# One f32 one-hot per tile in four slots, transposed through a strided bf16 view, in an edge-attention loop

### What is the reference?

```python
query = Q[j]                       # j = dst, i = src
key = K[i]
value = V[i]
scores = jnp.sum(query * key, axis=-1) / math.sqrt(d_k) + bias
alpha = graph_softmax(scores, j, num_nodes)
weighted = (alpha[..., None] * value).reshape(-1, DIM)
attn_out = jax.ops.segment_sum(weighted, j, num_segments=num_nodes)
...
out = jax.ops.segment_sum(x[src] + x[dst] + edge_attr, dst, num_segments=x.shape[0])
```

### Which lines change?

The bf16 one-hot `ahead` and the semaphore `s_ahead` are gone. `into` has four slots instead of two, one for each `g`, and is built by `match` two groups ahead, after `scores` and before `weigh`. TensorE transposes the upper bf16 half of each f32 element of it (a view with a stride of two elements). ScalarE copies the transposed one-hot after the exponential instead of before it, TensorE issues `query` ahead of `turn`, and the counts of `s_half` are moved by two for the two added slots.

```diff
-                    into = ph.sb("into", [P, 2, G, P])
-                    ahead = ph.sb("ahead", [P, 2, G, P], BF16)
+                    into = ph.sb("into", [P, 4, G, P])
...
+                    halves_of = into[:, :, :, :].rearrange("p a j n -> p (a j n)").bitcast(BF16).rearrange(
+                        "p (a j n t) -> p a j n t", a=4, j=G, t=2)
...
-                                        sp.wait_ge(s_half, 4 * v + g + 1)
+                                        sp.wait_ge(s_half, 4 * v + g + 3)
...
-                            def match_ahead(w, base, v, g):
-
-                                h, k = g % 2, 4 * v + g
-                                dve.wait_ge(s_t, k + 1)
...
-                            def match_into(w, base, v, g):
-
-                                h, k = g % 2, 4 * v + g
+                            def match(w, base, v, g):
+
+                                k = 4 * v + g
                                 dve.wait_ge(s_half, k + 1)
                                 for j in range(G):
-                                    last = dve.tensor_scalar(into[:, h, j, :], nodes[:, :], starts[:, bass.ds(w, 1)],
-                                                             dst_f[:, bass.ds(base + h * G + j, 1)], ALU.add, ALU.is_equal)
+                                    last = dve.tensor_scalar(into[:, g, j, :], nodes[:, :], starts[:, bass.ds(w, 1)],
+                                                             dst_f[:, bass.ds(base + (g % 2) * G + j, 1)], ALU.add, ALU.is_equal)
                                 last.then_inc(s_into, 1)
...
                                     for g in range(4):
+                                        scores(nexts[g // 2], v, g)
                                         if g < 2:
-                                            match_ahead(w, bases[1], v, g + 2)
+                                            match(w, bases[1], v, g + 2)
                                         else:
-                                            match_ahead(w_next, nexts[0], v + 1, g - 2)
-                                        scores(nexts[g // 2], v, g)
-                                        if g < 3:
-                                            match_into(w, bases[(g + 1) // 2], v, g + 1)
-                                        else:
-                                            match_into(w_next, nexts[0], v + 1, 0)
+                                            match(w_next, nexts[0], v + 1, g - 2)
                                         weigh(v, g)
...
-                                        copy_turned(v + (g + 2) // 4, (g + 2) % 4)
                                         act.wait_ge(s_score, SC * k + SC)
-                                        act.wait_ge(s_half, k + 1)
+                                        act.wait_ge(s_half, k + 3)
...
+                                        copy_turned(v + (g + 2) // 4, (g + 2) % 4)
...
-                            pe.sem_inc(s_half, 2)
+                            pe.sem_inc(s_half, 4)
...
-                                pe.wait_ge(s_ahead, k + 1)
+                                pe.wait_ge(s_into, 4 * v + g + 1)
                                 for j in range(G):
-                                    last = nc.tensor.transpose(t_ps[:, h, j * P:(j + 1) * P], ahead[:, h, j, :], ident16[:, :])
+                                    last = nc.tensor.transpose(t_ps[:, g % 2, j * P:(j + 1) * P], halves_of[:, g, j, :, 1], ident16[:, :])
...
-                                        pe.wait_ge(s_tc, 4 * v + g + 1)
+                                        query(w if g < 3 else w_next, v + (g + 1) // 4, (g + 1) % 4)
                                         turn(v + (g + 2) // 4, (g + 2) % 4)
-                                        query(w if g < 3 else w_next, v + (g + 1) // 4, (g + 1) % 4)
                                         h, k = g % 2, 4 * v + g
-                                        pe.wait_ge(s_into, k + 1)
```

More of the change, by code:

```diff
@@ L2085, in attend @@
                         ph.sem(n) for n in ("s_ld", "s_init", "s_idx", "s_seen", "s_ea_go"))
-                    s_into, s_ahead, s_t, s_tc, s_q, s_prod, s_score, s_exp, s_m, s_half, s_free, s_sum_st = (
-                        ph.sem(n) for n in ("s_into", "s_ahead", "s_turned_ps", "s_turned", "s_query", "s_prod", "s_score",
+                    s_into, s_t, s_tc, s_q, s_prod, s_score, s_exp, s_m, s_half, s_free, s_sum_st = (
+                        ph.sem(n) for n in ("s_into", "s_turned_ps", "s_turned", "s_query", "s_prod", "s_score",
                                             "s_exp", "s_weighted", "s_half_done", "s_acc_free", "s_sums_stored"))
-                    s_seen_dve = ph.sem("s_seen_dve")
                     s_rows = [ph.sem(f"s_rows{g}") for g in range(4)]
@@ L2158, in next_idx @@
                                 dve.tensor_copy(idx[:, g * G:(g + 1) * G], src_i[:, bass.ds(base + (g % 2) * G, G)]).then_inc(s_idx, 1)
-                            def match_ahead(w, base, v, g):
-                                h, k = g % 2, 4 * v + g
-                                dve.wait_ge(s_t, k + 1)
-                                for j in range(G):
-                                    last = dve.tensor_scalar(ahead[:, h, j, :], nodes[:, :], starts[:, bass.ds(w, 1)],
-                                                             dst_f[:, bass.ds(base + h * G + j, 1)], ALU.add, ALU.is_equal)
-                                last.then_inc(s_ahead, 1)
-                            def match_into(w, base, v, g):
-                                h, k = g % 2, 4 * v + g
+                            def match(w, base, v, g):
+                                k = 4 * v + g
                                 dve.wait_ge(s_half, k + 1)
                                 for j in range(G):
-                                    last = dve.tensor_scalar(into[:, h, j, :], nodes[:, :], starts[:, bass.ds(w, 1)],
-                                                             dst_f[:, bass.ds(base + h * G + j, 1)], ALU.add, ALU.is_equal)
+                                    last = dve.tensor_scalar(into[:, g, j, :], nodes[:, :], starts[:, bass.ds(w, 1)],
+                                                             dst_f[:, bass.ds(base + (g % 2) * G + j, 1)], ALU.add, ALU.is_equal)
                                 last.then_inc(s_into, 1)
@@ L2210, in _ @@
                             for g in range(2):
-                                match_ahead(0, start_lo, 0, g)
-                            match_into(0, start_lo, 0, 0)
+                                match(0, start_lo, 0, g)
                             with dve.Fori(0, NW) as w:
@@ L2254, in _ @@
                                         k = 4 * v + g
-                                        copy_turned(v + (g + 2) // 4, (g + 2) % 4)
                                         act.wait_ge(s_score, SC * k + SC)
-                                        act.wait_ge(s_half, k + 1)
+                                        act.wait_ge(s_half, k + 3)
                                         act.activation(values[:, g % 2, :, F:F + H2], score[:, g % 2].rearrange("p (j h) -> p j h", h=H2),
                                                        ACT.Exp).then_inc(s_exp, 1)
-                                act.wait_ge(s_half, 4 * end + 2)
+                                        copy_turned(v + (g + 2) // 4, (g + 2) % 4)
+                                act.wait_ge(s_half, 4 * end + 4)
                                 act.copy(attn[:, bass.ds(w, 1), :].squeeze(1), acc[:, 0:F + H2])
@@ L2311, in _ @@
                                         for j in range(G):
-                                            last = nc.tensor.matmul(acc[:, 0:2 * F + H2], into[:, h, j, :], values[:, h, j, :],
+                                            last = nc.tensor.matmul(acc[:, 0:2 * F + H2], into[:, g, j, :], values[:, h, j, :],
                                                                     start=False, stop=True, skip_group_check=True)
```

### What does the profiler show before the change?

How to read it: one execution, slowest core, us unless ns; L and a number is a source line. 1 busy time by engine, 2 the same in 40 slices (tenths; PEclk the granted TensorE clock), 3 DMA queues, 4 the chain that set the end, 5 groups by cost and what they waited for, 6 DMA issues and landing times. The chain is left out here.

```text
span 2933.7 us, 64637 instructions
## 1 busy us (share of the span) xinstructions
PE 2221.5 (76%) x13926; PEld 1708.7 (58%) x13927; DVE 2084.9 (71%) x7874; ACT 631.3 (22%) x1180; POOL 1791.4 (61%) x1855
## 2 busy tenths in 40 slices
PE   0398888989898888986799566767667676676748
PEld 0255555555555555555799455656666666566647
DVE  6577777777777777757466677777777777777755
ACT  0323233333323233331000111111111111111110
POOL 0377777777777777740001177777777777777732
PEclk9999999999999999995899555555555555555558
DMA  1245454545545454542100133333333333333330
GB/s 42 73 127 143 128 143 128 143 130 144 143 128 143 127 142 130 145 98 58 31 1 1 35 78 82 81 81 82 81 83 81 80 83 81 82 81 81 82 46 12
DMA packets 425527, 268.63 MB, mean 92 GB/s; under 512 B 334085, under 2 KB 375924, under 8 KB 425460
## 3 DMA queue, kind: packets, MB, share of 16 engines
q0 software_dynamic: 71040, 176.52, 23.9%
q1 hardware_dynamic: 284434, 49.42, 8.9%
q10 hardware_dynamic: 69986, 41.88, 4.7%
HBM read 231.16 MB, written 15.97 MB: 84 GB/s over the span
## 5 line engine op out<-in xcount | busy, mean ns | idle before, releaser
L875 POOL DMA_INDIRECT edges_rows<-table,edges_idx x888 | 872.3, 982 | 306.7 <-issue 222.1
L2118 POOL DMA_INDIRECT all_arena<-table_kv,edges_idx x888 | 855.5, 963 | 272.6 <-issue 256.4
L2312 PE MATMUL edges_acc<-edges_values,edges_into 128*128 128x136 f32 x1776 | 511.6, 461 | 258.5 <-DVE edges_values L2200 229.4
L2312 PEld LDWEIGHTS edges_acc<-edges_values,edges_into 128*128 128x128 f32 x1776 | 416.8, 329 | 305.8 <-DVE edges_values L2200 280.8
L1053 PE MATMUL edges_radial_ps<-edges_rows,edges_into_w 128*128 x1776 | 459.8, 395 | 93.9 <-SPq L892 74.2
L962 DVE TENSOR_SCALAR edges_cell<-first_ramp,first_strip_key,first_key 128x400 bf16<-128x400 f16 x1184 | 453.4, 383 | 0.0
L1053 PEld LDWEIGHTS edges_radial_ps<-edges_rows,edges_into_w 128*128 128x128 f32 x1776 | 318.9, 190 | 218.8 <-issue 178.6
L2165 DVE TENSOR_SCALAR edges_ahead<-edges_nodes,edges_starts,all_arena 128x128 bf16<-128x128 f32 x894 | 262.0, 362 | 175.1 <-issue 175.1
L961 DVE TENSOR_SCALAR edges_low<-first_places,first_src_low 128x128 bf16<-128x128 bf16 x1184 | 336.7, 284 | 0.0
L2246 ACT COPY edges_into_t<-edges_t_ps 128x384 bf16<-128x384 bf16 x298 | 142.5, 478 | 872.0 <-PE edges_t_ps L2280 862.0
L967 DVE TENSOR_SCALAR edges_into_w<-first_nodes,first_dst_f,first_weight 128x128 f32<-128x128 f32 x888 | 277.6, 370 | 0.0
(11 more groups left out here) (355 smaller groups left out, 2563.4 us busy)
## 6 DMA issues: line engine op xcount, KB each, us to landing
edges_values<-in_edge_attr SPq DMA_DIRECT2D x888, 32.0 KB
all_arena<-all_arena ACTq DMA_DIRECT2D x50, 400.0 KB
edges_rows<-table,edges_idx POOLq DMA_INDIRECT x888
all_arena<-table_kv,edges_idx POOLq DMA_INDIRECT x888
edges_attr<-in_edge_attr ACTq DMA_DIRECT2D x51, 256.0 KB
edges_bias<-bias_kept SPq DMA_DIRECT2D x296, 12.0 KB
bias_kept<-edges_bias_out ACTq DMA_DIRECT2D x52, 64.0 KB
radial<-edges_radial_out ACTq DMA_DIRECT2D x25, 130.0 KB
```

The source lines that it names most:

```text
L875: pool.indirect_dma_start(rows[:, n, :], None, table0, bass.IndirectOffsetOnAxis(ap=idx[:, n:n + 1], axis=0)).then_inc(s_rows[g], 16)
L2118: pool.indirect_dma_start(rows[:, n, :], None, table_kv, bass.IndirectOffsetOnAxis(ap=idx[:, n:n + 1], axis=0)).then_inc(s_rows[g], 16)
L2312: last = nc.tensor.matmul(acc[:, 0:2 * F + H2], into[:, h, j, :], values[:, h, j, :], start=False, stop=True, skip_group_check=True)
```

### How long did it take before?

| | whole span, busy us (share) | 2100 to 2500 us, busy us of 400 |
|---|---|---|
| TensorE matmul | 2221.5 (76%) | 278.76 |
| TensorE weight load | 1708.7 (58%) | 244.60 |
| VectorE | 2084.9 (71%) | 291.28 |
| ScalarE | 631.3 (22%) | 67.37 |
| GpSimd | 1791.4 (61%) | 303.96 |
| granted TensorE clock | | 0.50 |
| DMA engines | | 0.38 |

### Did it help?

The edit hardly moved the run time (-0.36%).

The changed kernel took 2929.26 us (median, 2926.6 to 2932.76) beside 2939.43 us; the ratio is 0.9964 with a 95% interval of 0.9953 to 0.9975, so 7.3 to 13.8 us less. The forecast was 2931 us, with a range of 2922 to 2941 us.

The account below looks back on a forecast made before the run. The prediction took GpSimd's back-to-back row gathers to bound the attention loop. Half of about 16 us of gather disturbance would go with the removed comparisons: 2939 - 8 = 2931 us, range 2922 to 2941 us.

Parts of the forecast that it names:

- the gathers are the bound: Attention loop: GpSimd's 888 row gathers run back to back, 888 x (963 ns + 0.3 us) = 1121 of 1126 us.
- the removed VectorE time is not the gain: Attention loop: 894 VectorE comparisons, 262 us busy, go away, but none of VectorE's work is on the chain setting the end.
- what can shrink is the stretching of gathers: GpSimd in the attention loop: gathers beside VectorE work run longer than 0.94 us undisturbed; disturbance costs about 16 us.
- the forecast term: GpSimd gathers in the attention loop: 8 us less stretching, taken off 2939 us.
- a half of it goes because half of the comparisons go: Attention loop: a half of the 16 us of gather disturbance, 8 us, goes with the removed VectorE comparisons.
- the strided transposes and the new orders are hidden: TensorE and ScalarE: transposes (155 us) would be hidden even at twice the length; order changes stay within similar slack.
- The way to a slower kernel that was named: Strided transposes or late copy push TensorE's 3 us per group past GpSimd's 3.8 us; about 2970 us; slower: chance 0.06.

### Why was the prediction right, and where a step of it was not?

**That the gathers are the bound, and that the removed VectorE time is not the gain: right.** The forecast argued that GpSimd's 888 row gathers run back to back, so that 262 us less of VectorE work can't come back as time. After the change GpSimd's idle time ahead of gathers was the same 272.6 us to the tenth, VectorE waited 430.9 us for rows to land, and the kernel became 10.2 us faster (2939.43 to 2929.26 us), not hundreds.

**That what can shrink is the stretching of gathers: right, and it is where the time went.** The mean gather fell from 963 to 954 ns, 855.5 to 847.2 us in all; that is 8.3 us, and the forecast term was 8 us. The forecast put the disturbance at 16 us; counted from the trace it is 19.9 us over 941 ns each, of which 11.6 us were left after the change.

**That a half of it goes because half of the comparisons go: this step failed, and its size fitted by luck.** The forecast charged the stretching to the comparisons, in proportion to their number. The main cause of the measured gain is another: VectorE's multiplication of gathered value rows with exponentials (`weigh`, 0.35 us) reads two operands in SBUF, and a gather stands still until it is over if it is running at the gather's critical moment, 0.15 to 0.19 us after the gather's start. In the kernel before that happened in 46 gathers and cost 11.9 us; after the change in 26, for 4.7 us. That is 7.2 of the 8.3 us. Gathers that had a comparison at that moment were stretched by 5.7 us in all before and 4.6 us after, 1.0 us less, where the forecast had 8 us for this. With all comparisons kept, and only one operand of `weigh` taken from PSUM (its product is then not the weighted values), the kernel before took 2928.97 us, beside 2942.26 us as it was (ratio 0.9955, 0.9941 to 0.9970), and its gathers fell from 855.5 to 845.5 us. So at least a half of the 19.9 us had never been the comparisons' own. What the removed ones cost by themselves is smaller: with that edit in both kernels, the one without the bf16 comparisons has 4.5 us less of gather time (845.5 to 841.0 us).

The comparisons are still what the change took away that counted. With them put back, unread, into the changed kernel it took 2940.66 us (ratio 0.9997, 0.9988 to 1.0007) and its gathers 963 ns again. What they do, by the counts, is make VectorE late. In a group of three tiles for which VectorE had to wait for rows, the multiplication begins clear of that moment, 0.52 to 0.61 us after a gather's start in the median of each kernel; over the kernel before, the changed one and the four variants of them that were run, 214 of 217 meetings of the multiplication with a gather's start lie in the other groups, to which VectorE came without such a wait. The change took these late groups from 193 to 48 of 296, and the comparisons put back made them 126, with 54 meetings. How late also counts: with 888 reductions of 128 elements in the place of the comparisons, 276 ns each where the comparisons put back took 354 ns, 75 groups were late, the multiplication began in them 0.93 us after a gather's start in the median, only 2 meetings came about, and the kernel took 2927.89 us (0.9951) at 948 ns a gather. Reductions of the comparisons' length were not run, so it is open how much of that is their kind and how much their length.

**That the strided transposes and the new orders are hidden: right.** The transposes took 144.8 us after 155.2 us, 297 ns each after 312; but the granted clock between 1700 and 2800 us was 0.55 after 0.50, the lower of its two levels (1.2 GHz), so it was at the upper one (2.4 GHz) for part of the time, and what the strided read costs by itself is not shown. The way to a slower kernel that was named, TensorE becoming longer than GpSimd's 3.8 us per group, stayed far: TensorE waited 394.8 us for one-hots. With the comparisons back, slots, views and orders together made no difference that the runs can tell from zero.

The Trainium skill, SBUF — State Buffer, section "Who interferes with whom", says that a VectorE instruction with two SBUF inputs contends with a GpSimd instruction that reads SBUF, that the lock is exclusive, and that the order of issue decides who is blocked. This case agrees on the contention: the gather's stop lasts until `weigh` ends (0.82 us are left after it, at 1744.43, 1709.05 and 2123.77 us), and with one operand from PSUM a meeting costs 34 ns in the mean (2.2 us over 66) instead of 258 ns (11.9 us over 46). On the order it doesn't agree if the starts of the instructions are taken: the gather began first, at 1743.93 us, `weigh` at 1744.08 us, and it was the gather that stood still. The same section says that `tensor_reduce` never contends on this chip and that `tensor_scalar` can enter a mode that uses both ports, and so can contend. The traces fit that: the added reductions stretched the gathers whose critical moment they covered by 5 ns, the comparisons put back by 22 ns, and comparisons were held up by gathers while no reduction was.

### What carries over to other kernels?

Where GpSimd's gathers are the bound, a VectorE change is worth what it does to the length of a gather: read the mean ns of the gathers before and after, and look in the timeline at what VectorE runs in the first 0.2 us of the long ones. Ask of each operation where its operands lie, and not only how long it is: one operand of a 0.35 us multiplication taken from PSUM took 10.0 us off the gathers here (13 us off the kernel, with a product that is not the wanted one), where removing 894 comparisons took 8.3 us (10 us). Ask too whether the other engine waits for the gathers or runs late: here it was in the late groups that its operations met a gather's start. A sum that lands on the measured number by sharing a cost out in proportion to counts is not yet an explanation; keep the counted work and change what you think it does.

### What did the runs show of the hardware that was not expected?

- A gather has one sensitive moment. It takes 0.94 us alone, and if a VectorE multiplication of two SBUF operands is running about 0.12 us after its start, it ends 0.82 us after that multiplication (818 ns in the median of the 46 cases of the kernel before, and of the 26 after). In the later part of the gather the multiplication costs little: where it began 0.4 to 1.1 us after a gather's start, the gather was over 941 ns by 7 ns in the mean in the kernel before (209 gathers) and by 17 ns in the changed kernel (254).
- The holding goes both ways: comparisons of 0.34 us were stretched to as much as 0.56 us, and ended 48 ns after the gather's end in the median.
- A VectorE multiplication with one operand in PSUM takes as long as the one with both in SBUF (351 and 355 ns), but leaves the gather at 1.00 us where 1.26 us were due.
- VectorE reductions of 128 elements were not held by gathers (888 of them, none over 288 ns) and hardly disturb them (5 ns in the mean on the 218 gathers that they met at the sensitive moment).
